# Attention, output projection and a quantised FFN in one kernel: projections streamed just ahead of use, x in smaller units, the rotation and the FFN weight's preparation moved, the output projection begun in the last pair of heads

### Which function is being tuned?

```python
# x: (2, 8192, 1024) f32; 16 heads of 64; window w = 256, chunks of 256 queries over 768 keys
q = rope(x @ Wq.T + bq) / 8          # the rotation's angle depends on the HEAD index, not on the token
k = rope(x @ Wk.T + bk)
v = x @ Wv.T + bv
scores = q_chunk @ k_3chunks.T       # valid: xq <= y <= xq + 2w, inside the sequence
ctx = softmax(where(valid, scores, -inf)) @ v
x = layernorm(x + ctx @ Wo.T + bo)
# FFN: activations and weight quantised in blocks of 32 to the fp6 (E2M3) grid, then dequantised
x = layernorm(x + (deq(x) @ deq(weight).T + bias))
```

### Which lines change?

The order of the program is rebuilt. Projections are one stream, spread by `spread()` so that each is made just ahead of its first use, over all 80 rounds, the last pair's too; the scores start after nine chunks (K 2, V 6, Q 1). x comes in 10 units of 256 tokens, laid out by the host so that a unit is contiguous, and its conversion goes on beside the first rounds. The folds on TensorE are gone: K stays unrotated, and Wq alone is turned, by the combined rotation, in four VectorE operations a pair. The FFN weight's 16 parts are spread over rounds 4 to 66. The masks and the rounding of the FFN weight move from GpSimd to VectorE. Wo is split earlier in the last pair, the output projection of the first three tiles and the first norms run inside that pair, and the FFN loop starts from there. The inverse root is an Ln and an Exp in place of a Sqrt and a reciprocal.

```diff
...
-KR, QR, VR = 7, 6, 30
+ROUNDS = NC * GP // 2
+KR, QR, VR = 5, 4, 30
 NPB = 4
+LEAD = 2
+NEARLY_O = 3
 RSTEPS = (0, 1, 4, 2, 3)
 MAGIC = 1.5 * 2.0 ** 20
+PE_US = {"K": 5.2, "Q": 5.2, "V": 2.6}
...
+    ca, sa = np.cos(emb[:, 0]), np.sin(emb[:, 0])
+    cb, sb = np.cos(emb[:, 1]), np.sin(emb[:, 1])
+    own = np.stack([ca * ca + sb * sb, sa * sa + cb * cb], axis=1).reshape(-1)
+    other = np.repeat(sb * cb - sa * ca, 2)
+    return np.stack([own, other]) * 0.125
...
-def next_pair(c):
-
-    j = 10 if c % 2 == 0 else 0
-    cc = c // 2 if c % 2 == 0 else c // 2 + 1
-    v = [("V", cc, j + i) for i in range(10)] if cc < 4 else []
-    k = [("K", c, i) for i in range(5)]
-    q = [("Q", c, i) for i in range(4)]
-    out = [k[0], q[0], k[1]] + v[0:2] + [q[1]] + v[2:4] + [k[2]] + v[4:6] + [q[2]]
-    return out + v[6:8] + [k[3]] + v[8:10] + [q[3], k[4]]
...
+def first_use(ev):
+
+    kind, c, i = ev
+    if kind == "K":
+        return 10 * c + max(0, 5 * (2 * i - 2)) // 4
+    if kind == "Q":
+        return 10 * c + 5 * 2 * i // 4
+    return 20 * c + 5 * max(0, (i - 4) // 2) // 4 + 1
...
+FIRST = [("K", 0, 0)] + [("V", 0, j) for j in range(6)] + [("Q", 0, 0), ("K", 0, 1)]
+
+
+def spread():
+
+    todo = [("K", c, i) for c in range(NC) for i in range(5)]
+    todo += [("Q", c, i) for c in range(NC) for i in range(4)]
+    todo += [("V", c, j) for c in range(NC // 2) for j in range(20)]
+    todo = sorted((ev for ev in todo if ev not in FIRST),
+                  key=lambda ev: (first_use(ev), ev[1], ev[2]))
+    due, total = [], 0.0
+    for ev in todo:
+        total += PE_US[ev[0]]
+        due.append((first_use(ev) - LEAD, total))
+    rounds, done, line = [], 0.0, 0.0
+    for k in range(ROUNDS):
+        line += max([0.0] + [(d - line) / max(1, at - k + 1) for at, d in due])
+        take = []
+        while todo and done < line - 1e-6:
+            ev = todo[0]
+            old = previous(ev)
+            if old is not None and last_use(old) > k:
+                break
+            take.append(todo.pop(0))
+            done += PE_US[ev[0]]
+        rounds.append(take)
+    assert not todo
+    return rounds
...
+def program_order():
+
+    rounds = spread()
+    made = {ev: k for k, r in enumerate(rounds) for ev in r}
+    extra = [[] for _ in range(ROUNDS + 1)]
+    for c in range(1, NC):
+        extra[made["K", c, 0] - 3].append(("wk", c, 0))
+        extra[made["Q", c, 0] - 2].append(("wq", c, 0))
+    for c in range(1, NC // 2):
+        for h in range(2):
+            extra[made["V", c, 0] - 3 + h].append(("wv", c, h))
+    for k in range(16):
+        extra[4 * k + 4].append(("wfa", k))
+        extra[4 * k + 5].append(("wfc", k))
+        extra[4 * k + 6].append(("wt", k))
+    last = 10 * (NC - 1)
+    extra[last - 3].append(("wost", 0))
+    for k in range(8):
+        extra[last + k // 2].append(("wo", k))
+    for i in range(3):
+        extra[last + 2 + i].append(("ctx", i))
+    extra[last + 4].append(("res", 0))
+    for t in range(NEARLY_O):
+        for h in range(2):
+            extra[last + 5 + 2 * t + h].append(("O", t, h))
+    extra[last + 7].append(("N", 0))
+    extra[last + 8].append(("X", 0))
+    extra[last + 9].append(("N", 1))
+
+    x = [("x", u, h) for u in range(2, NU) for h in range(2)]
+    out = [("wk", 0, 0), ("x", 0, 0), ("x", 1, 0), ("x", 0, 1), ("x", 1, 1), FIRST[0],
+           ("wv", 0, 0), ("wv", 0, 1)]
+    for i, ev in enumerate(FIRST[1:]):
+        out += [x.pop(0), ev]
+        if i == 2:
+            out.append(("wq", 0, 0))
+    for k in range(ROUNDS + 1):
...
+NRAW = 3
+XE = {ev: n for n, ev in enumerate([e for e in ORDER if e[0] == "x"])}
+
+XSLOT = [0, 1, 2, 0, 1, 2, 0, 1, 0, 1]
+XNEXT = {0: 3, 1: 4, 2: 5, 3: 6, 4: 7, 6: 8, 7: 9}
...
-        def fold(ev):
-            name, c, h = ev
-            k = ("wk", "wq").index(name)
-            n = RAW.index((name, c, 1))
-            if h == 0:
-                e.wait_ge(s_raw[n % 2], 16 * (n // 2 + 1))
-                if k == 0:
-                    e.wait_ge(s_rot[c % 2], 16 * (c // 2 + 1))
-            po_ = bank_free(ev)
-            for i in range(4):
-                kc = 4 * h + i
-                ins = e.matmul(po_[:, i * 128:(i + 1) * 128], raw[n % 2][:, kc * 128:(kc + 1) * 128],
-                               rot[c % 2][:, k * 128:(k + 1) * 128], start=True, stop=True)
-            ins.then_inc(s_pj, 1)
...
+            elif kind == "O":
+                oproj(ev[1], ev[2])
...
-        for s in range(NSLOT):
-            if s < NT:
+        for s in range(2, NSLOT):
+            if NEARLY_O <= s < NT:
                 oproj(s, 0)
-            if 0 <= s - 2 < NT:
+            if s - 2 < NT:
                 transpose_xd(s - 2)
-            if s < NT:
+            if NEARLY_O <= s < NT:
                 oproj(s, 1)
-            if 0 <= s - 2 < NT:
+            if s - 2 < NT:
                 ffn(s - 2, 0)
...
+            e.activation(small[:, 3:4], small[:, 3:4], AF.Ln, bias=ceps[:], scale=1.0).then_inc(done, 1)
+            e.wait_ge(done, 2 * u + 1)
+            e.activation(small[:, 4:5], small[:, 3:4], AF.Exp, bias=0.0, scale=-0.5).then_inc(done, 1)
...
+            elif kind == "N":
+                norm_1(ev[1])
+            elif kind == "X":
+                xd_hi(ev[1])
...
+        def turn_wq(ev):
+
+            c = ev[1]
+            n = RAW.index(ev)
+            r = raw[n % NRAW][:]
+            r4, t4 = [a.rearrange("p (k o two) -> p k o two", k=8, two=2) for a in (r, turn[:])]
+            r3 = r.rearrange("p (k o) -> p k o", k=8)
+            g = rope_sb[c % 2]
+            own = g[:, 0:128].unsqueeze(1).broadcast_to([128, 8, 128])
+            other = g[:, 128:256].rearrange("p (o two) -> p o two", two=2)
+            e.wait_ge(s_raw[n % NRAW], 16 * (n // NRAW + 1))
+            e.wait_ge(s_rope[c % 2], 16 * (c // 2 + 1))
+            for i in range(2):
+                e.tensor_tensor(t4[:, :, :, i], r4[:, :, :, 1 - i],
+                                other[:, :, i].unsqueeze(1).broadcast_to([128, 8, 64]),
+                                op=ALU.mult).then_inc(s_turn, 1)
+            e.wait_ge(s_turn, 4 * c + 2)
+            e.tensor_tensor(r3, r3, own, op=ALU.mult).then_inc(s_turn, 1)
+            e.wait_ge(s_turn, 4 * c + 3)
+            e.tensor_tensor(r, r, turn[:], op=ALU.add).then_inc(s_turn, 1)
...
+        def round_wf(k):
+            e.wait_ge(s_wa, 8 * k + 6)
+            e.tensor_tensor(wfr[:], wfr[:], wfe[:], op=ALU.add).then_inc(s_wa, 1)
+            e.wait_ge(s_wa, 8 * k + 7)
+            e.tensor_tensor(wfr[:], wfr[:], wfe[:], op=ALU.subtract).then_inc(s_wa, 1)
+            e.wait_ge(s_wa, 8 * k + 8)
+            e.tensor_tensor(s3(wfr[:]), s3(wfr[:]), spread_to(wfs[:, 16:32], 16),
+                            op=ALU.mult).then_inc(s_wfd, 1)
+
+        def mask_probs(g):
+            e.wait_ge(s_exp, g + 1)
+            for st in range(2):
+                r = step_of(2 * g + st)[2]
+                if r not in (0, 1, 4):
+                    continue
+                c0, n, m0 = {0: (0, 256, 0), 1: (128, 128, 0), 4: (0, 128, 128)}[r]
+                p = pf[g % 2][:].rearrange("p (h q) -> p h q", h=2)[
+                    :, :, st * 256 + c0:st * 256 + c0 + n]
+                m = mask[:, m0:m0 + n].unsqueeze(1).broadcast_to([128, 2, n])
+                ins = e.tensor_tensor(p, p, m, op=ALU.mult)
+            ins.then_inc(s_mask, 1)
...
+            elif kind == "N":
+                t = ev[1]
+                mean_var(l1[t % 2], s_st1, t, s_m1, s_v1)
+                shift(l1[t % 2], s_rt1, t, s_i1)
+            elif kind == "X":
+                quantise(ev[1])
+                round_off(ev[1])
+                scale_back(ev[1])
...
-    @block.gpsimd
-    def _(e):
-        e.wait_ge(s_const, 96)
-        k_wf = 0
-        for ev in ORDER:
-            kind = ev[0]
-            if kind == "wfa":
-                k = ev[1]
-                t, m = wft[k % 2][:], wfe[k % 2][:]
-                e.wait_ge(s_wfm, k + 1)
-                e.tensor_tensor(t, t, m, op=ALU.add).then_inc(s_wfp, 1)
-                e.wait_ge(s_wfp, 2 * k + 1)
...
```

More of the change, by code:

```diff
@@ L18 @@
 TOK = NP * T
+NU = 10
 MHAT = 30.0
@@ L32, in rope_tables @@
     freqs = np.arange(H, dtype=np.float64)[:, None] * inv[None, :]
[L33 to L43, removed]
+    emb = np.concatenate([freqs, freqs], axis=-1).reshape(-1, 2)
+    ca, sa = np.cos(emb[:, 0]), np.sin(emb[:, 0])
[3 more added lines that the diff above has]
+    return np.stack([own, other]) * 0.125
 def step_of(s):
@@ L111, in attention_order @@
             out += [("PV", 2 * k - 2), ("PV", 2 * k - 1)]
-        if k < last // 2:
+        if k < ROUNDS:
             out += [("P", 2 * k), ("P", 2 * k + 1)]
[L114 to L126, removed]
+        side, x = x[:3] + (list(rounds[k]) if k < ROUNDS else []), x[3:]
         done = [q for q in range(NC * 8) if (5 * q + 4) // 4 + 1 == k]
         side[1:1] = [("C", q) for q in done]
```

(219 more changed lines are left out.)

686 lines of the change are left out of this document (281 added, 405 removed).

### Where does the old version spend its time?

The page is one execution under the profiler, slowest core; times in us unless marked ns, Lnnn a source line. Parts: engine busy times, 40 slices in busy tenths (PEclk is TensorE's granted clock), DMA queues, the critical chain, the costliest instruction groups (busy, mean ns, idle before and its releaser), DMA issues.

```text
span 1459.2 us, 30485 instructions; the slowest of 8 cores (1446.1 to 1459.2 us)
## 1 busy us (share of the span) xinstructions
PE 1336.9 (92%) x11904; PEld 843.4 (58%) x11904; DVE 728.4 (50%) x1076; ACT 707.8 (49%) x1046; POOL 234.3 (16%) x228
## 2 busy tenths in 40 slices
PE   4888889999999999999999999996677999999976
PEld 3545557767766766676775776655433444444432
DVE  2566744344433443343343433444546776776772
ACT  2222245455555555565555556667733344344342
POOL 0133321212122112122121122223200000000000
PEclk8877789999999999999999999998888999999988
DMA  9232230000100000110000000004631222121001
GB/s 272 93 115 55 69 84 23 9 30 24 41 30 9 27 27 9 41 32 22 27 9 27 9 9 17 12 13 145 214 98 58 73 73 85 46 73 44 30 15 44
DMA packets 74735, 77.72 MB, mean 53 GB/s; under 512 B 21600, under 2 KB 59744, under 8 KB 74336
## 3 DMA queue, kind: packets, MB, share of 16 engines
q1 hardware_dynamic: 74592, 75.76, 17.2%
HBM read 54.77 MB, written 20.97 MB: 52 GB/s over the span
## 4 chain that ended last, share of the span: by engine, by line
PE 60%; DVE 15%; ACT 10%; issue 8%; POOL 4%; SPq 1%; DMA 1%; DVEq 1%; ACTq 0%; POOLq 0%
PE pv L495 10%; PE pj L422 8%; PE pj L423 8%; PE pj L424 8%; PE sps L468 6%; PE pj L437 3%; PE pj L439 3%; PE pj L438 3%; POOL pf L948 2%; PE pj L399 2%; ACT pf L658 1%; ACT junk L693 1%; ACT junk L696 1%; ACT z L707 1%; DVE tq L879 1%
## 5 line engine op out<-in xcount | busy, mean ns | idle before, releaser
L742 DVE TENSOR_TENSOR pl<-pf,ph 128x1024 bf16<-128x1024 f32 x160 | 199.4, 1263 | 274.0 <-ACT ph L614 272.0
L948 POOL TENSOR_TENSOR pf<-pf,mask 128x256 f32<-128x256 f32 (+1 forms) x192 | 186.0, 990 | 683.5 <-ACT pf L658 683.5
L614 ACT ACTIVATE ph<-pf 128x1024 bf16<-128x1024 f32 x160 | 165.7, 1055 | 83.7 <-POOL pf L948 83.7
L658 ACT ACTIVATE pf<-sps,killb 128x1024 f32<-128x1024 f32 (+2 forms) x232 | 179.6, 846 | 2.3 <-PE sps L468 2.0
L437 PE MATMUL pj<-wv_hi,xh 128*128 128x256 bf16 x528 | 146.6, 278 | 0.0
L439 PE MATMUL pj<-wv_hi,xl 128*128 128x256 bf16 x528 | 146.3, 277 | 0.0
L438 PE MATMUL pj<-wv_lo,xh 128*128 128x256 bf16 x528 | 146.3, 277 | 0.0
L495 PE MATMUL pv<-ph,va 128*64 128x256 bf16 (+1 forms) x1152 | 107.0, 265 | 29.4 <-DVE pl L742 21.2
L566 PE MATMUL pff<-wf_hi,xth 128*128 128x512 bf16 x256 | 99.8, 390 | 20.7 <-DVE xtl L897 16.9
L422 PE MATMUL pj<-xh,wk_hi 128*128 128x512 bf16 x296 | 114.0, 385 | 0.7 <-DVE xl L742 0.7
L423 PE MATMUL pj<-xl,wk_hi 128*128 128x512 bf16 x296 | 113.7, 384 | 0.0
(11 more groups left out here) (153 smaller groups left out, 2397.1 us busy)
## 6 DMA issues: line engine op xcount, KB each, us to landing
xst<-xt SPq DMA_DIRECT2D x20, 512.0 KB, 8.0
xr<-xq SPq DMA_DIRECT2D x16, 512.0 KB, 3.6
out<-ot SPq DMA_DIRECT2D x16, 512.0 KB, 2.7
raw<-wk SPq DMA_DIRECT2D x8, 512.0 KB, 3.6
raw<-wvt SPq DMA_DIRECT2D x8, 512.0 KB, 3.8
wfraw<-wf SPq DMA_DIRECT2D x16, 256.0 KB, 3.5
raw<-wq SPq DMA_DIRECT2D x8, 512.0 KB, 3.4
ctx_scr_hi<-cst_hi SPq DMA_DIRECT2D x64, 64.0 KB, 1.6
```

What stands on the lines that cost most here:

```text
L614: return e.activation(dst, src, AF.Identity, bias=bias, scale=1.0)
L658: ins = e.activation(dst[:, :, p0:p0 + n], src[:, :, p0:p0 + n], AF.Exp, bias=killb[:, key:key + 1], scale=1.0)
L742: sub = lambda o, a, b: e.tensor_tensor(o, a, b, op=ALU.subtract)
L948: ins = e.tensor_tensor(p, p, m, op=ALU.mult)
```

### How long did it take before?

| | before |
|---|---|
| time, median of 3 | 1450.92 us (1450.83 to 1452.82) |
| profiled execution's own time | 1460.71 us |
| its span (slowest core) | 1459.2 us (cores 1446.1 to 1459.2) |
| TensorE matmul busy | 1336.9 us, 92%, 11904 instructions |
| VectorE busy | 728.4 us, 50% |
| ScalarE busy | 707.8 us, 49% |
| GpSimd busy | 234.3 us, 16% |
| DMA | 77.72 MB, mean 53 GB/s |

### Did it help?

Change in run time: -4.5%.

The changed kernel took 1385.4 to 1386.4 us, against 1450.8 to 1452.8 us before: ratio 0.9547, 95% interval 0.9529 to 0.9566, or 66 us less. In some executions (here 1438.3 and 1581.0 us) part of the cores ran at a lower clock than the rest, so the times in this document are those of the other executions or, where it says so, of the other cores. The kernel is faster, as forecast, but 89 us above the 1297 us predicted and 51 us above the range.

The account below looks back on a forecast made before the run. TensorE was taken to bound the kernel: 1274 us of full-speed work less 38 us of folds leaves about 1236 us, plus 61 us of idle time or low clock gives 1297 us, range 1270 to 1335 us.

Parts of the forecast that it names:

- the front's gain: Stage before the scores: attention begins after nine chunks, so the stage at clock 0.78 shrinks to loading first x and weights.
- 38 us of folds go and 1236 us of work stay: TensorE: removing the folds, 31.1 + 7.0 = 38 us of matmuls, lowers full-speed work from 1274 to about 1236 us.
- 12 us before the first matmul: Start of the kernel: 12 us of TensorE idle time estimated to stay before its first matmul.
- 15 us of low clock in the first rounds: First rounds of attention: 15 us estimated to stay lost at low clock.
- 12 us in the last pair and its hand-over: Last pair and hand-over to the FFN: 12 us estimated to stay, with projections and output projections beside its probabilities.
- 22 us at the end: End of the kernel: 22 us estimated to stay for the last tile's chain.
- VectorE, at about 70% busy, should follow: Attention: VectorE should keep up, though a long run of its work ahead of a drained bank can stop TensorE some microseconds.
- VectorE was to gain 150 us: VectorE: masks, turn of Wq and rounding add some 150 us by estimate to 728 us busy.
- the 84 us that the prediction read as lost before 210 us: TensorE before 210 us in the old kernel: 84 us of the 185 us of idle time or low clock.
- The strongest case against a gain: Attention's 80 rounds: VectorE delays each over 2 us; clock 0.78 adds 216 us, about 1510 us; chance of slower 0.03.

### Why was the prediction right in its direction and 89 us off?

**What made the kernel faster.** The main cause is that the FFN weight's preparation left the first stage, where its chain of VectorE, GpSimd and TensorE had stopped the matmuls (TensorE waited 23 us for the inputs of its transposes alone): with it left out of the kernel before, and the order of the scores untouched, the time fell by 55 us, from 1451 to 1396 us, and the first scores moved from 193 to 135 us. That run leaves the work out altogether, while the changed kernel still does it later, with about 10 us of transposes on TensorE (12 us before), so 55 us is an upper bound for the move. The second cause is read from the traces and was not tried alone: the rotation's folds, 38 us of f32 matmuls, are no longer on TensorE, and the work at full speed fell from 1274 to about 1234 us. The traces of the two kernels also give a balance of the time lost to idleness or low clock: 48 us less before 210 us, 49 us more in attention behind it, 22 us less in the last pair and the hand-over (42 us in place of 64 us), and 16 us less in the FFN and at the end (17 us in place of 33 us). No run shows which of the edits gave the last two. The prediction gave the front's gain to an attention that starts after nine chunks. The run without the FFN weight shows that most of it comes without any early score; what the early start adds by itself was not tried.

**The work.** The forecast was that 38 us of folds go and 1236 us of work stay. That held, at about 1234 us.

**The step that failed: what stays idle.** The prediction put 61 us beside the work: 12 us before the first matmul, 15 us of low clock in the first rounds, 12 us in the last pair and its hand-over, 22 us at the end. The trace has 150 us: 22 us up to 60 us, 69 us from 60 to 900 us, 42 us in the last pair and hand-over, 1 us in the FFN, 16 us at the end. The two ends came out near their size, in part by luck: the first matmul started at 13.0 us, as forecast, but of the other 9 us lost up to 60 us only 2 us are the low clock that was to cost 15 us, and the rest are waits; the tail took 17 us with the FFN where 22 us were forecast. The two terms that failed are these:

- *Attention: nothing forecast past the first rounds, 69 us measured from 60 to 900 us.* The prediction said that VectorE, at about 70% busy, should follow, and that a long run of its work may stop TensorE for some microseconds; it gave this no term in the sum. VectorE was 61% busy, less than forecast, and still the main cause of the missing gain. It runs what it is given in order, and each of the seven turns of Wq (5.1 us of VectorE with the low half of the turned weight) shares its round with a step of the FFN weight (2.1 us for a rounding, some 3 us for a quantising), by the arithmetic of the two spreadings. This run of work, 8.6 us from the turn's start at 388.8 us to the end of the rounding, stands ahead of the next masks and drained banks; what TensorE has to do meanwhile does not cover it, and it stops for 4.6 to 6.5 us, seven times, and then runs some microseconds at 1.2 GHz: of the 69 us some 45 us are idle time and 24 us the clock. With the FFN weight's parts two rounds later, nothing else changed, the kernel took 1354 us in place of 1386 us, and the seven stops fell from 38.0 to 18.1 us; the rest of them is the turn's own. With that, the turn on GpSimd and the last pair's loads reordered, 7 us were lost in attention in place of 69 us, and the six cores of the profiled execution that kept their clock ended at 1317 us at the latest (two others at 1341 us). That it is the order of VectorE's work and not the amount is shown by the shift: VectorE was as busy with it (838 us) as without (840 us). Nor are the masks the cause: with them back on GpSimd the kernel still took 1378 us.
- *Last pair and hand-over, 12 us forecast, 42 us measured.* The projections and output projections that were to fill the pair did, up to 950 us (TensorE busy all the 50 us from 900 us on). Then VectorE waits in order for a residual tile that is queued behind 2 MB of FFN weight and two bias rows: 18.5 us, of which TensorE stands 13.6 us. With the loads in another order the wait was 9.1 us, TensorE's stop 4.2 us, and the kernel took 1376 us. The first tile's quantisation (8.9 us of TensorE's time) and the second's, which stands ahead of the first tile's low half (7.4 us), are the rest of it by the timeline; no run took them away.

Two smaller terms: VectorE was to gain 150 us and gained 111 us (728 to 840 us), and the 84 us that the prediction read as lost before 210 us come from a core whose clock was below that of six others in that execution (0.78 against 0.89 to 0.92), so about 10 us of them are not the kernel's.

The strongest case against a gain, in the prediction, was VectorE delaying every round by over 2 us and keeping the clock low throughout, at 1510 us. The mechanism was the right one, but it strikes at the seven turns and hardly in the rest of the 80 rounds.

The Trainium skill's page "PSUM — Partial Sum Buffer", section "Engine vs sequencer instructions", says that the queues of ScalarE, VectorE and GpSimd are strict FIFO. The traces agree: at 392.8 us in the changed kernel ScalarE had stood 5.1 us for the turned weight, with scores ready behind it (TensorE had ended them by 389 us), and VectorE's 18.5 us wait for a residual held the masks back.

The miss of another expectation belongs here as well. With the turn alone moved to GpSimd the time fell by 24 us, where 41 to 61 us had been expected. Two low halves that take 2.36 us alone took 6.64 us beside a turn, and VectorE's busy time stayed at 839.7 us although the turns' 30.5 us had left it. The slowing is not the whole of the miss: with the FFN weight's parts shifted and the last pair's loads reordered as well, the low halves were slowed as much (1.27 us on the average in both runs, 1.22 us in the changed kernel), and only 7 us were lost in attention.

**Not settled.** About 10 us of the difference between the two profiled executions belong to the one of before: its core 5, the slowest, started the scores at 202.0 us and its core 0, at a higher clock, at 193.2 us. The 66 us of the timed runs are the figure to use, and the 75 us between the two spans is not.

### What carries over to other kernels?

An engine's busy share says nothing of whether it can be added to: look for the longest run of its work that stands ahead of what TensorE waits for, and compare it with the work that TensorE has left when the run begins. When two periodic side jobs are spread over the rounds, list the rounds in which they meet, and shift one; here that was worth 31 us and cost nothing. Moving work to a second engine may give less than its length: here 30.5 us moved to GpSimd left VectorE as busy as before. And put a wait for a DMA on a shared in-order engine only where the data has long landed, or issue its load ahead of bulk loads that are needed later.

### What did the runs show of the hardware that was not expected?

GpSimd slows VectorE much more in some pairs of operations than in others. Beside the f32 turn on GpSimd, VectorE's f32 steps of the FFN weight took 2.65 and 2.70 us in place of 0.69 us each, and three masks 3.96 us in place of 1.35 us. In the timeline of the run with the turn on GpSimd:

```profile
484.30 2.65 DVE L857 TENSOR_TENSOR wfr<-wfr,wfe 128x512 f32<-128x512 f32 x1
487.05 2.70 DVE L859 TENSOR_TENSOR wfr<-wfr,wfs 128x512 f32<-128x512 f32 x1
```

In the kernel before, with masks on GpSimd all through attention, the low half of the probabilities took 1.26 us on the average, against 1.22 us in the changed kernel with GpSimd idle. But with the masks put back on GpSimd in the changed kernel, the FFN weight's multiplications took 1.07 us in place of 0.69 us. The Trainium skill's page "GPSIMD Engine Reference", section "8. Key points", says that GpSimd shares its SBUF interfaces with VectorE, with contention for VectorE instructions in a 2-port mode or with two SBUF inputs. The slowed operations named here have two SBUF inputs, so the trace agrees. The size, up to 3.9 times, is this run's.

A short stop costs more than its length: after stops of 4.6 to 6.5 us the granted clock fell from 2.4 to 1.2 GHz, and in the changed kernel the stretch from 210 to 900 us, busy 655.3 of 690 us, lost another 20 us to a mean clock of 0.97.
